# Cross-attention layer on one core: TensorE's order in the second chunk, and eight more filler transposes

**Profile.** The page is one execution under the profiler, slowest core; times in us unless marked ns, Lnnn a source line. Parts: engine busy times, 40 slices in busy tenths (PEclk is TensorE's granted clock), DMA queues, the critical chain, the costliest instruction groups (busy, mean ns, idle before and its releaser), DMA issues.

```text
span 385.5 us, 6288 instructions
## 1 busy us (share of the span) xinstructions
PE 368.9 (96%) x2440; PEld 289.9 (75%) x2440; DVE 258.4 (67%) x443; ACT 171.5 (44%) x224; POOL 80.8 (21%) x71
## 2 busy tenths in 40 slices
PE   7878969999999999999999999999999999999996
PEld 7655447378857996688858986788768885789896
DVE  4882484578948887578948786688856991674251
ACT  3475515562564345542554345644545255431220
POOL 7389102600230023300330024200320020002000
PEclk9999998999999999999999999999999999999999
DMA  7763333026201640135201730144201520100101
GB/s 259 275 177 77 82 92 74 1 49 171 27 2 57 160 89 0 56 75 144 27 0 54 189 55 0 54 103 115 28 30 37 155 27 2 54 2 2 54 0 56
DMA packets 19365, 28.06 MB, mean 73 GB/s; under 512 B 2395, under 2 KB 11407, under 8 KB 19087
## 3 DMA queue, kind: packets, MB, share of 16 engines
q1 hardware_dynamic: 18048, 25.75, 25.4%
q10 hardware_dynamic: 1039, 1.37, 1.0%
q0 software_dynamic: 256, 0.63, 0.6%
HBM read 7.93 MB, written 4.19 MB: 31 GB/s over the span
## 4 chain that ended last, share of the span: by engine, by line
PE 80%; DVE 6%; DMA 5%; ACT 4%; SPq 2%; issue 1%; ACTq 0%
PE ps L886 23%; PE ps L827 22%; PE ps L841 8%; PE ps L716 7%; PE ps L856 7%; PE ps L742 5%; PE ps L910 5%; PE ps L756 3%; DMA x<-in_x 3%; DMA q_stack<-neg_max_t 2%; SPq L259 2%; ACT probs L463 2%; DVE xt_lo L692 1%; DVE neg_max L549 1%; DVE x2t_lo L629 1%
## 5 line engine op out<-in xcount | busy, mean ns | idle before, releaser
L463 ACT ACTIVATE probs<-ps 77x1024 f32<-77x1024 f32 x64 | 61.6, 1017 | 59.5 <-PE ps L910 59.4
L483 ACT ACTIVATE h_full<-ps,par 128x512 f32<-128x512 f32 x64 | 43.9, 688 | 83.8 <-PE ps L827 83.7
L886 PE MATMUL ps<-w_hi,h_hi 128*128 128x256 f32 x256 | 75.3, 294 | 0.1
L886 PE MATMUL ps<-w_lo,h_hi 128*128 128x256 f32 x256 | 72.0, 281 | 0.0
L886 PE MATMUL ps<-w_hi,h_lo 128*128 128x256 f32 x256 | 71.9, 281 | 0.0
L375 POOL TENSOR_TENSOR x<-x,b_row 128x1024 f32<-128x1024 f32 x8 | 20.4, 2552 | 215.8 <-PE ps L716 215.8
L886 PEld LDWEIGHTS ps<-w_hi,h_hi 128*128 128x128 f32 x256 | 48.1, 188 | 17.9 <-issue 17.5
L549 DVE TENSOR_REDUCE neg_max<-ps 128x8 fp32r<-128x616 f32 x64 | 48.0, 793 | 8.3 <-PE ps L756 8.1
L604 DVE TENSOR_TENSOR h_lo<-h_full,h_hi 128x1024 fp32r<-128x1024 f32 x32 | 51.7, 1615 | 1.1
L886 PEld LDWEIGHTS ps<-w_lo,h_hi 128*128 128x128 f32 x256 | 48.2, 188 | 0.0
L886 PEld LDWEIGHTS ps<-w_hi,h_lo 128*128 128x128 f32 x256 | 48.2, 188 | 0.0
(11 more groups left out here) (91 smaller groups left out, 543.1 us busy)
## 6 DMA issues: line engine op xcount, KB each, us to landing
q_stack<-qt_hi SPq DMA_DIRECT2D x64, 128.0 KB, 2.6
x<-in_x SPq DMA_DIRECT2D x8, 512.0 KB, 3.8
q_stack<-qt_lo SPq DMA_DIRECT2D x32, 128.0 KB, 2.6
out<-x SPq DMA_DIRECT2D x7, 512.0 KB, 2.8
q_stack<-neg_max_t SPq DMA_DIRECT2D x8, 256.0 KB, 4.3
h_full<-in_w1T SPq DMA_DIRECT2D x1, 1024.0 KB, 9.3
h_full<-in_w2T SPq DMA_DIRECT2D x1, 1024.0 KB, 11.2
probs<-in_wkvT ACTq DMA_DIRECT2D x1, 512.0 KB, 5.9
```

The source lines that it names most:

```text
L463: act.activation(probs[0:NK, g % PTR, :, :], PAIR[g % 2][0:NK], ACT.Exp, scale=SCALE).then_inc(S["exp_ready"], 1)
L483: act.activation(h_full[:, f, :], BANK[CD[f % 2]], ACT.Silu, bias=par[:, B1 + f:B1 + f + 1]).then_inc(S["h_full_ready"], 1)
L886: last = pe.matmul(BANK[CD[s]][:, q * D:(q + 1) * D], h[a][:, f, (2 * s + q) * P:(2 * s + q + 1) * P], w2[w][:, f, :], start=(f == 0 and q ...
```

**Starting point.**

| what | before |
|---|---|
| time, median of 3 (lowest to highest) | 385.67 us (385.22 to 386.44) |
| profiled execution, its own time | 387.2 us |
| its span in the profile | 385.5 us |
| mean granted TensorE clock | 0.995 |
| busy: TensorE / weight load / VectorE / ScalarE / GpSimd | 96% / 75% / 67% / 44% / 21% |

**Reference program.**

```python
q  = layernorm(x, ln_q_g, ln_q_b) @ Wq.T
kv = layernorm(ctx, ln_kv_g, ln_kv_b) @ Wkv.T          # k, v
attn = softmax(einsum('bhqd,bhkd->bhqk', q, k) * scale)
x  = x + einsum('bhqk,bhkd->bhqd', attn, v) @ Wo.T + bo
h  = silu(x @ W1.T + b1)
out = x + h @ W2.T + b2
```

**Patch.** In the second chunk's part 1, value groups 0 to 2 and pairs 4 to 7 come around the first chunk's hidden tiles 0 and 1, one tile between each two groups, instead of after both tiles; the function then returns, since no older chunk has `down_tile` work there. In part 2 of the first chunk's phase, `keep_busy(BANK["D"], 8)` is put ahead of `turn_max`. The amount of other work is the same. ScalarE, VectorE, GpSimd and the DMA queues keep their orders.

```diff
                     pair_scores(2)
                     pair_scores(3)
+                    values(core, 0)
+                    pair_scores(4)
+                    pair_scores(5)
                     up_tile(FIRST, 0)
+                    values(core, 1)
+                    pair_scores(6)
+                    pair_scores(7)
                     up_tile(FIRST, 1)
+                    values(core, 2)
+                    return
...
                 for j in range(1, QT):
 
-                    if not (second(core) and j == 1):
-                        pair_scores(2 * j)
-                        pair_scores(2 * j + 1)
+                    pair_scores(2 * j)
+                    pair_scores(2 * j + 1)
...
                 up_tiles(7)
+                if first(tail):
+                    keep_busy(BANK["D"], 8)
                 if front is not None:
                     turn_max(front)
```

**Effect.** About level: a run takes 0.46% less time than it did.

| what | before | after |
|---|---|---|
| time, median (lowest to highest), 6 executions each | 385.62 us (385.22 to 386.61) | 384.01 us (383.29 to 385.12) |
| ratio after/before, 95% interval | | 0.9954 (0.9932 to 0.9975) |
| profiled execution's span | 385.5 us | 383.4 us |
| mean granted clock of the profiled execution | 0.995 | 0.996 |

The kernel became 1.6 us faster in the median. In the two profiled executions the spans differ by 2.1 us.

What follows compares the result with a forecast made beforehand. The prediction took TensorE to bound the kernel. From 385.67 us it took off 1.48 us for the clock and 0.4 us for the order, and added 0.1 us for the broadcast: 383.9 us, range 383.0 to 385.5.

Steps and rivals of the forecast that it cites:

- the larger term of the sum: First output projection: its 24 matmuls run at full clock, 3.12 us instead of 4.60, saving 1.48 us.
- The clock term: First output projection: fillers fill the first gap, the clock stays up, and 4.60 us becomes 3.12, saving 1.48 us.
- the fillers keep the clock up although a 1.2 us gap remains: Ahead of the first output projection: expected, without being sure, that the clock stays up once eight transposes fill the first gap.
- the fillers end when the maxima are ready: Ahead of the maxima's transposes: eight new transposes, about 1.0 us, fill the first gap and end about when maxima are ready.
- The order term: Second chunk: a 1.5 us hidden tile covers each pair of exponentials, pair 5 hardly waits; gives about 0.4 us.
- The broadcast of the maxima: Starts at 55.8 us, takes 4.3 us, lands about when a full-clock projection ends (60.2 us); may keep 0.1 us of gain.
- time saved early reaches the end: TensorE is busy 302.86 of 306 us from 79 us on, so time saved before should reach the end nearly whole.

Runs made afterwards that it cites:

- the second comparison: The changed kernel unaltered, timed again in 12 executions beside 28 of the kernel before on one chip: 383.94 against 384.75 us, ratio 0.9988 (0.9974 to 1.0002).

**Why the prediction was right, and which of its steps was not.**

The prediction was 383.9 us with a range of 383.0 to 385.5; measured were 384.01 us. The time is right; the larger term of the sum had the right mechanism and the wrong size.

**The main cause.** The change works through TensorE's clock and through one wait. Ahead of the first output projection TensorE waits about 1.0 us for the last score maxima (the first gap), turns them, issues eight old fillers and waits 1.2 us for the split of the projection's input (the second gap). (1) Eight more filler transposes make it rarer that the clock falls to 1.2 GHz. No single comparison is large enough to show this; all of them together do. Over all kernels with the first gap open and eight fillers in the second (before, and the new order alone), 31 of 63 executions had a fall somewhere, five of them two, together 36 falls; with either gap filled, 12 of 50 had one and none had two. Without any fillers in the two gaps it was 8 of 9. A fall costs 1.52 us where it hits the projection (4.60 against 3.08 us), and executions with one fall are 1.2 and 1.5 us above those without on the two chips (medians of the kernel before, 385.79 against 384.61 and 385.72 against 384.20 us). 0.57 less 0.24 falls per execution at about 1.35 us is 0.45 us, an estimate. (2) The new order takes 0.41 us out of the second chunk's stage: it lasts 12.11 to 12.14 us in the three traces with the old order and 11.67 to 11.71 us in the five with the new one. Both together are about 0.9 us, and the change timed again, 12 executions against 28, gave 0.81 us in the median and 0.85 us in the mean. (With the falls of these executions alone, 13 in 28 against 3 in 12, the estimate is 0.7 us.)

**The clock term, predicted as 1.48 us: the step that failed in size.** I read from one profiled execution that the clock was at 0.54 in the projection, and took it as what the kernel before always does. The cost was right, 1.52 us where the fall came; that every execution pays it was wrong. With the new order alone, without the eight new fillers, the profiled execution had both gaps open and ran the projection in 3.08 us at full clock. With the fillers alone put in, the kernel was 0.7 us faster, not 1.5. The Trainium skill, TensorE: Matmul & The Clock Gate, Part 1, states that the monitor behind the clock gate looks at activity in windows that run freely and are not tied to the kernel's start, so that the slow stretch at the start of the same kernel varies from run to run. The traces agree about the start: the 44 filler transposes with which every kernel here begins took 6.41 to 7.95 us in the eight traces. The falls later in the kernel vary as well: the kernel before had one in 24 of 53 executions.

**That the fillers keep the clock up although a 1.2 us gap remains.** In the traces it did: in the changed kernel, traced twice, and with the fillers alone, the stretch behind that gap was granted 1.00. That is weak evidence, as one trace with both gaps open was granted 1.00 there too. Filling the second gap instead did as well (one fall in ten). With neither gap filled the clock fell in eight of nine executions, and within the projection in the trace. That the filled kernels never fall at the projection is not shown.

**That the fillers end when the maxima are ready.** Right: the transposes of the maxima came 0.17 us earlier in the trace than before (54.48 against 54.65 us), about as much as the kernel was ahead at 50 us (0.16 us), so the fillers cost nothing.

**The order term, predicted as 0.4 us.** Right in cause and size: the wait of 0.42 us of pair 7 is gone, pair 5 does not wait in its new place, and the stage shrank from 12.12 to 11.71 us. With the fillers alone it stayed at 12.11 us; with the order alone it was 11.71 us. In executions without a fall the kernels with the new order are 0.3 to 0.6 us below the kernel before on their chip (383.91 and 383.78 against 384.20 us, 384.05 against 384.61 us); those with the old order and more fillers are 0.2 us below it, which no trace explains and which shows how fine these medians are. ScalarE's idle stretch of 3.37 us behind pair 3, which became one of 0.38 us and a later one of 1.28 us, was worth nothing more: TensorE was busy meanwhile.

**The broadcast of the maxima, predicted to keep back 0.1 us.** It kept nothing: the first pair started 3.01 us after the projection's start (56.96 to 59.97 us), with no wait recorded.

**That time saved early reaches the end.** Right: 2.08 us ahead at 76 us, 2.1 us at the end of the profiled executions. From the end of that stage to the end of the kernel all eight traces took 307.4 to 307.6 us.

**Why the first comparison showed 1.6 us.** All six executions of the kernel before took 385.22 us or more; in the later comparisons 24 of the 25 executions of it at that level had a fall; four of the six of the changed kernel had a clock of 1.000 and a median of 383.5 us. A sample in which the kernel before nearly always meets the fall gives nearly the full 1.9 us of my sum. That this is what happened is inferred: none of those six has a recorded clock. The execution that was profiled (387.2 us) is not among them and was slower than all of them; it had the fall and, besides, the input that came late (projection at 57.11 us against 55.2 to 55.7 us in the traces without trouble near the start). So the agreement of 384.01 with 383.9 us owes something to chance. The interval of the second comparison, 0.9974 to 1.0002, holds the 0.9978 that 0.85 us would be and also no gain at all; that of the first, 0.9932 to 0.9975, does not.

**What stays open.** How the falls divide between the start and the projection is known only for traced executions. The falls that remain in filled kernels are consistent with the one near 12 us that the changed kernel's trace shows, where the change has no part, but only that one was traced. The traces do show what is different ahead of this early fall. The 44 filler transposes at the start were soonest done in the two traces that had it (6.42 and 6.41 us, against 6.67 to 7.95 us in the six others), and TensorE then waited 0.70 and 1.07 us for the normalised context, against at most 0.49 us in the others. These rows are from the changed kernel and from the new order alone:

```profile
9.11 1.52 PE L716 MATMUL ps<-ident,o_raw 77*128 77x77 f32 x8 [0.70 <-DVE o_raw L562]
```

```profile
9.47 1.52 PE L716 MATMUL ps<-ident,o_raw 77*128 77x77 f32 x8 [1.07 <-DVE o_raw L562]
```

More transposes there might prevent it; no run tried this.

**What to carry to other kernels.**

Before a stretch of low clock is put into a sum, look at the mean clock of many executions: one trace shows that the fall can happen there, not how often, and its worth is the cost times the change in frequency. Where TensorE waits several times within a few microseconds, fill one of the gaps with work that ends before the awaited result; these runs do not tell which one is best, and with one of them filled, filling the other as well brought nothing measurable. And in a stage with a chain through another engine, spread the independent work between the links: the gain is the idle time of the bounding engine (0.41 us here), not that of the engine that it feeds (3.37 us of waiting on ScalarE before the change).

**What the runs showed of the hardware that I had not expected.**

- The same program lost its clock in some executions and not in others: 24 of 53 executions of the kernel before had a mean clock of 0.996 or less, 29 one of 0.998 or more, with 1.2 to 1.5 us between the medians of those with one fall and those with none.
- The clock fell at the projection after idle stretches of 0.69, 1.01 and 1.18 us within some 6 us (the kernel before) and of 0.69, 1.01 and 2.06 us (new order without fillers), and stayed up in another execution (the new order alone) over gaps of 0.69, 1.02 and 1.18 us.
- Near 12 us of the changed kernel's trace the clock fell although TensorE was counted busy for 0.96 and 0.76 us of the two microseconds around 11 us; from 8 to 9 us it had been busy for 0.41 us. In the kernel before, which kept the clock there, it was 0.96, 0.77 and 0.95 us.
- The same 44 transposes at the start took from 6.41 to 7.95 us. Half a microsecond held four or five of them at first and seven later; the step came at 5.0 us in the two traces with the early fall and between 5.5 and 8.0 us in the others, although the profile grants a clock of 1.00 all along. That the step is the clock rising is inferred.
